# Fourier products between the two last output projections of a vision tower, and the last tiles' weight and convolution-input work in another order

## What was changed

It makes four edits. The three Fourier products stand between the two last output projections instead of behind both. Ten weight sets instead of eight stand ahead of the norm, so the order of the sets changes with `W_NORM`, and the first weights of the shared experts are the eleventh and twelfth set instead of the ninth and tenth. ScalarE makes the first half of tile 2's `u` behind the last tile's two copies of normed tokens (`back`) instead of between the weight sets, and copies the Fourier products out ahead of the second projection's result. VectorE makes the second half of tile 2's `u`, which ScalarE made before.

```diff
-W_NORM = 8
+W_NORM = 10
 W_ORDER = list(range(NS, NS + W_NORM)) + list(range(NS)) + list(range(NS + W_NORM, 2 * NX))
@@ ScalarE
             high_weights(0, 1)
             keep_sums(TILES - 1)
-            high_weights(1, 3)
-            conv_input(TILES - 2, 0)
-            high_weights(3, 5)
-            conv_input(TILES - 2, 1)
-            high_weights(5, W_NORM)
+            high_weights(1, W_NORM)
             for half in range(2):
                 back(TILES - 1, half)
-            for half in range(2):
-                back_out(TILES - 1, half)
+            conv_input(TILES - 2, 0)
+            back_out(TILES - 1, 0)
             act.wait_ge(k_T, 1)
             nc.scalar.copy(ksb[:, :], bank[3][0:L, 384:512]).then_inc(k_ready, 1)
+            back_out(TILES - 1, 1)
             high_weights(W_NORM, W_NORM + 2)
             conv_input(TILES - 1, 0)
             high_weights(W_NORM + 2, 2 * NX)
@@ VectorE
             for half in range(2):
                 output_stats(TILES - 1, half)
+            dve.wait_ge(rstd_ready[1], TILES - 1)
+            for g in range(GP):
+                n = GP + g
+                p = 2 * GP * (TILES - 2) + n
+                last = V.tensor_scalar(u[:, p, :], h[:, p, :], rstdu[(TILES - 2) % 2][:, n:n + 1], shift[(TILES - 2) % 2][:, n:n + 1],
+                                       ALU.mult, ALU.add)
+            last.then_inc(u_ready[1], 1)
             low_weights()
@@ TensorE
             transpose_weights(W_SUMS, W_NORM)
             for half in range(2):
                 transpose_norm(TILES - 1, half)
-            for half in range(2):
-                project_out(TILES - 1, half)
+            project_out(TILES - 1, 0)
 
             pe.wait_ge(ld_skip, 16)
             pe.wait_ge(at_ready, 1)
             MM(bank[3][0:L, 384:512], dft[:, 0:L], kt[:, 10, :], start=True, stop=False)
             MM(bank[3][0:L, 384:512], dft[:, L:2 * L], kt[:, 11, :], start=False, stop=False)
             MM(bank[3][0:L, 384:512], ident[0:L, 0:L], skip[:, :], start=False, stop=True).then_inc(k_T, 1)
+            project_out(TILES - 1, 1)
             transpose_weights(W_NORM, 2 * NX)
```

## The program it belongs to

```python
h = tokens(x)             # 16x16 patches @ W_patch + pos; coordinates and spinors; layer norm; @ W_out -> (64, 49, 128)
u = layernorm(h)          # the convolution's input
# K (49 taps per channel) from sums over 64 poles at the 49 roots of unity:
at_roots = c_scale * (k00 - k01 * k10 / (1.0 + k11))
K = ifft(at_roots).real   # "Fourier products": two small matmuls with cosines and sines, and D as a third
h = h + irfft(rfft(u, 98) * rfft(K, 98))[:, :49] + u * D   # a causal convolution over the 49 tokens
h = h + ffn(layernorm(h)) # 2 shared experts and the best 2 of 8 routed ones; weights (512x128) and (128x512) for each
```

## The kernel as it stood

| | |
|---|---|
| time, median of 3 runs | 396.15 us (394.8 to 398.51) |
| the profiled execution | 394.0 us |
| its span in the trace | 392.1 us, 7110 instructions |
| PE busy | 354.7 us (90%) |
| PEld busy | 282.4 us (72%) |
| ACT busy | 193.8 us (49%) |
| DVE busy | 192.6 us (49%) |
| POOL busy | 181.7 us (46%) |
| mean granted clock of PE | 0.965 of full speed |

### One profiled run, no edit

One profiled execution on the slowest core, in us unless ns is written; L12 is line 12 of the kernel. 1 busy time (PEld: TensorE's weight loads), 2 busy tenths in 40 slices (PEclk: granted clock), 3 DMA queues, 4 the chain that ended last, 5 costly groups with the idle time before them and its releaser, 6 DMA issues.

```text
span 392.1 us, 7110 instructions
## 1 busy us (share of the span) xinstructions
PE 354.7 (90%) x2484; PEld 282.4 (72%) x2484; DVE 192.6 (49%) x603; ACT 193.8 (49%) x424; POOL 181.7 (46%) x225
## 2 busy tenths in 40 slices
PE   1799999999878999699979899989999999989894
PEld 1567677776757878257766789888898988887762
DVE  1948777879893125958993121111211212121295
ACT  1667938773857310655712334434444354445484
POOL 7051365472302400800345777777777777731200
PEclk9999999999977999699977999999999999999999
DMA  7947699400112520220005145354444545743484
GB/s 183 266 137 184 191 241 314 168 0 0 47 80 90 194 90 3 82 82 1 2 0 209 56 174 207 137 176 168 176 168 162 188 170 172 230 173 120 130 251 127
DMA packets 22300, 54.38 MB, mean 139 GB/s; under 512 B 4569, under 2 KB 10129, under 8 KB 22269
## 3 DMA queue, kind: packets, MB, share of 16 engines
q1 hardware_dynamic: 17917, 46.35, 35.8%
q0 software_dynamic: 3968, 7.41, 6.7%
q10 hardware_dynamic: 384, 0.23, 0.2%
HBM read 28.10 MB, written 6.93 MB: 89 GB/s over the span
## 4 chain that ended last, share of the span: by engine, by line
PE 44%; issue 20%; DVE 13%; POOL 8%; POOLq 5%; ACT 4%; DMA 3%; DVEq 2%; SPq 1%; ACTq 0%
PE bank L1599 13%; PE bank L1628 13%; PE bank L1615 7%; DVE dT L906 3%; PE bank L1349 2%; DVE Am L1241 2%; POOL QT L623 2%; PE bank L1568 2%; POOLq L605 2%; POOL rstd L601 2%; PE bank L1669 2%; DMA rk<-rd 2%; PE bank L1580 1%; PE bank L1579 1%; PE bank L1581 1%
## 5 line engine op out<-in xcount | busy, mean ns | idle before, releaser
L838 ACT ACTIVATE gf<-bank,wb 128x256 f32<-128x256 f32 (+1 forms) x128 | 46.7, 448 | 65.7 <-PE bank L1599 65.7
L683 POOL DMA_INDIRECT rd<-og,give x56 | 55.2, 985 | 30.5 <-DVE og L1277 16.8
L676 POOL DMA_INDIRECT xg<-yd,take x56 | 54.3, 970 | 24.7 <-issue 16.5
L1599 PE MATMUL bank<-x,wb 128*128 128x256 f32 (+1 forms) x256 | 55.9, 358 | 5.0 <-issue 5.0
L1628 PE MATMUL bank<-wb,gf 128*128 128x128 f32 x448 | 55.3, 275 | 1.0 <-DVE og L1277 1.0
L1628 PEld LDWEIGHTS bank<-wb,gf 128*128 128x128 f32 x448 | 54.4, 192 | 2.2 <-DVE og L1277 1.2
L1599 PEld LDWEIGHTS bank<-x,wb 128*128 128x128 f32 x256 | 42.9, 190 | 11.6 <-issue 6.5
L1615 PE MATMUL bank<-gf,ws 128*128 128x392 f32 x128 | 47.6, 517 | 0.6 <-ACT acc L844 0.6
L838 ACT ACTIVATE gf<-bank,vcol 128x392 f32<-128x392 f32 x64 | 32.3, 588 | 28.7 <-PE bank L1581 28.7
L1270 DVE COPY x<-bank 128x256 f32<-128x256 f32 (+1 forms) x32 | 12.5, 391 | 64.1 <-PE bank L1599 64.1
L1383 PE MATMUL bank<-patchT,Wp 128*128 128x392 f32 x96 | 37.4, 515 | 0.0
(11 more groups left out here) (278 smaller groups left out, 615.9 us busy)
## 6 DMA issues: line engine op xcount, KB each, us to landing
wb<-tab SPq DMA_DIRECT2D x32, 578.0 KB, 3.2
Xc<-in_x SPq DMA_DIRECT2D x11, 784.0 KB, 6.0
rk<-rd SPq DMA_DIRECT2D x8, 392.0 KB
Tt<-kpad SPq DMA_DIRECT2D x8, 300.1 KB
raw<-in_L_ffn_rw SPq DMA_DIRECT2D x1, 2048.0 KB, 10.1
out<-osb SPq DMA_DIRECT2D x8, 196.0 KB
Tt<-kpad SPq DMA_DIRECT2D x2, 600.2 KB
Tt<-kpad SPq DMA_DIRECT2D x1, 1200.5 KB
```

Source lines behind the costliest of these rows:

```text
L676: G.indirect_dma_start(out=xg[i % AHEAD][:, t, :], out_offset=None, in_=yd[:, :], in_offset=bass.IndirectOffsetOnAxis(ap=take[:, at:at + 1 ...
L683: G.indirect_dma_start(out=rd[:, :], out_offset=bass.IndirectOffsetOnAxis(ap=give[:, at:at + 1], axis=0), in_=og[i % OGS][:, t, :], in_off ...
L838: nc.scalar.activation(gf[q % 2][:, o, 0:width(q)], bank[o][:, 0:width(q)], ACT.Gelu, bias=bias1(n, o)).then_inc(act_done, 1)
L1599: last = MM(bank[o][:, 0:width(q)], wb[i % WB][:, FO + o * 128:FO + (o + 1) * 128], x32[i % 2][:, 0:width(q)], start=True, stop=True)
```

## Timing with the edit

New time over old: 1.0081, so slower.

The changed kernel took 398.87 us (median of 20 runs, 396.67 to 401.06), the kernel before 395.6 us beside it: a ratio of 1.0081 with a 95% interval of 1.0060 to 1.0101, so it is slower by 0.8%, about 3.2 us. The ratios and intervals leave out executions much slower than the rest of their kernel, such as one of 452.58 us of the kernel before, and so differ somewhat from the quotient of two medians. The profiled execution took 398.48 us, its span is 396.7 us.

A forecast was written before the change was run, and what follows sets the result against it. A chain of small steps between the last tile and the convolution was taken to set the time: 2.7 - 1.0 = 1.7 us later, plus a little for a lower clock, giving 398.2 us, range 395.6 to 400.6.

The forecast's parts named there:

- The second projection ends 2.7 us later: On TensorE, Fourier products wait for the roots ahead of the second projection, which ends near 120.3 instead of 117.57 us.
- The chain behind it moves as much: Behind the second projection, GpSimd's start moves from 119.64 to about 122.4 us, `u` from 122.34 to about 125.1.
- Two weight sets fewer behind `u` give back 1.0 us, at 0.51 us a set: Behind `u`, TensorE has five weight sets left instead of seven; at 0.51 us each that gives back 1.0 us.
- A little for a lower clock, because TensorE's gaps grow: A small unstated amount added to the net 1.7 us, for a lower TensorE clock as its gaps grow.
- Slower by over 1%, with the convolution's first microseconds at the low clock: Last five sets at 0.82 us each (1.6 us more), convolution's first microseconds also at lower clock: about 401 us; chance 0.20.
- The eight early sets run more smoothly, but the roots hide it: The earlier eight weight sets run more smoothly without `u` between them, but waiting for the values at the roots hides this.
- The Toeplitz loads start earlier for nothing: The Toeplitz loads start earlier, which nothing waits for; no size given.

## Review

### Why the prediction was right, and which step of it missed

**The main cause of the slowdown, 0.81% (0.60 to 1.01) or about 3.2 us, is the place of the three Fourier products.** They read the values at the roots, which VectorE has ready at 116.13 us in the profile of the kernel before and at 116.45 us in that of the changed one. Put ahead of the second output projection, they make it wait as well. With only the products moved, the kernel before took 399.4 us, 0.78% more than before; with only the products put back, the changed kernel took 394.51 us, 0.43% less than before. With the products in their new place, but fed from values that are ready earlier, it took 396.07 us, no different from before, so by the times the wait is most of it and not the order; the one trace of that kernel, of an execution of 398.61 us, has only 1.2 of 3.6 us back. A good part of what the wait costs is the lower clock: with unread matmuls in TensorE's gaps 0.47 to 0.70 points of the 0.81 came back by the ratios (the 0.47 with an interval that touches the changed kernel's), and less by the medians.

The time came nearer to the forecast than the sum did. The forecast of 398.2 us was a rise of 2.05 us above 396.15; the kernel before took 395.6 us beside the changed one, and the rise was 3.27 us. That the older median of 3 runs stood 0.55 us higher is luck.

- **The second projection ends 2.7 us later.** Right. It ended at 120.70 instead of 117.57 us, 3.1 us later, of which 0.3 us was there before the change acts. The idle time in front of the products, ended by VectorE's last step, is the wait that was forecast, but it took 3.07 us instead of some 1.3: the first projection ended 1.4 us earlier, at 113.53, and the values at the roots came no earlier.
- **The chain behind it moves as much.** Right. ScalarE started tile 3's half of `u` at 125.47 instead of 122.34 us, held by GpSimd's inverse root.
- **Two weight sets fewer behind `u` give back 1.0 us, at 0.51 us a set.** This step missed. There were five sets instead of seven, but they took 4.36 us together, 0.87 us each, and the stretch from `u` to the convolution grew by 0.8 us instead of shrinking by 1.0. The price of 0.51 us was read where TensorE had the full clock. In the changed kernel it ran these sets at a granted clock of 0.50, 1.2 GHz, until 131 us. With unread matmuls in TensorE's gaps the clock was 1.00 there and the stretch took 4.69 us, 0.97 less than before, so the credit was right for the full clock alone. The place of the products is not the only way to the low clock: with the products put back behind both projections the last five sets took 4.07 us and this stretch grew by 0.5 us, and with the products alone moved the last seven took 5.01 us.
- **A little for a lower clock, because TensorE's gaps grow.** The mechanism was right, the "little" that was added for it too small: 2.8 us later at `u` and 0.8 behind it make 3.6 us to the convolution, where 1.7 and a little were forecast. Before, TensorE worked without a gap from 114 to 122 us, and the clock was full when the last sets came. In the changed kernel it was busy for 1.69 of the 4.5 us ahead of them (123 to 127.5 us), and they ran at half. The Trainium skill, in "TensorE: Matmul & The Clock Gate", Part 1, says that the low clock is the default and that activity releases it; the trace agrees: with unread matmuls in the gaps the last five sets took 2.59 us, and the stretch from the roots to the convolution 11.91 instead of 15.49 us (11.87 before). The time with the gaps filled so was 396.92 us, 0.34% above before (-0.02 to 0.70). With 20 unread matmuls ahead of the products, which then began 4 us later than in the changed kernel, it was 397.88 us, 0.11% above before (-0.19 to 0.42) and below the changed kernel's 0.81%.
- **Slower by over 1%, with the convolution's first microseconds at the low clock.** The first half of this rival came true: it had the five sets at 0.82 us each, and they took 0.87. The second half did not: the clock rose just ahead of the convolution, whose first 64 matmuls took 4.58 us against 4.73 before, so nothing was added there.
- **The eight early sets run more smoothly, but the roots hide it.** Right in the changed kernel's trace: the first projection ended 1.4 us earlier (113.53 against 114.94), and TensorE then waited for the roots. Most of the 1.4 us is the clock: its eight matmuls took 1.12 us at 1.00 instead of 2.02 at 0.50. This is not so in every execution: with the same edits up to there, the trace with 20 unread matmuls had 2.03 us at 0.50.
- **The Toeplitz loads start earlier for nothing.** Right. The store that they follow was issued at 118.39 instead of 119.34 us; the convolution began right behind the last transposes.

What stays open: the three other edits gain 0.43% (0.13 to 0.73) when the products stay behind both projections, but nothing that can be seen when they are moved (0.81% with them, 0.78% without). The one trace of that faster kernel shows only 0.3 us of it between the roots and the convolution (11.58 against 11.87 us), and its last five sets still ran at the low clock, 4.07 us.

### What to carry to other kernels

Before work is moved ahead of a step on an engine that runs in order, compare the time when its operand is ready with the time when that step starts today: here 116.1 against 114.9 us, and everything behind the step waited for an operand that it did not need. Price the work behind a new gap at the lower clock as well as at the full one; here a credit of 1.0 us, which did show with the gaps filled, became a cost of 0.8. Weight transposes whose inputs lie ready are work for such a gap; placing them there was not tried.

### What the runs showed of the hardware

Fewer transposes took longer: 20 took 4.36 us at a granted clock of mostly 0.50, where 28 took 3.56 us at 1.00. The clock also came back behind transposes alone: from 127.64 us on TensorE did nothing but fp32 transposes of weights, and the granted clock, 0.50 from 127.5 to 131, was 1.00 from 132 on. With the products put back behind both projections it did nothing else from 123.71 us to the convolution at 127.71, and the clock, 0.50 from 126 to 127, was 1.00 from 127.7 on. The Trainium skill says in "TensorE: Matmul & The Clock Gate", Part 4, that transposes don't count as busy for the clock in the same way as other matmuls; here the measurement is otherwise, and it decides for this kernel.

A matmul of 128x128 in fp32 that only fills time is not small: one, two records in the trace, took 0.24 us at a granted clock of 1.00 (2.84 us for 12), and 0.46 us at 0.50 (3.19 us for 7).

One small step of GpSimd, on 98x8 values in fp32, took 0.20 to 0.27 us nearly everywhere in seven traces, and 1.69 us in two of them just ahead of the last tile's norm; in one of these VectorE began that norm at 110.70 instead of 109.33 us.
